# Graph network on one core: a convolution's input scale from a bound on the weights, and the next pass's parts made block by block in a second buffer

## What was changed

The scale of passes 2, 3 and 5 comes from an upper bound on their input: GpSimd takes the positive part of the weights, TensorE sums its columns with a matrix of ones during the first block of pass 1 (two layers) and of pass 4 (one), and VectorE forms the bound and the scale in a few small instructions. The maximum over the blocks and its hand-over through TensorE are gone. As soon as a block of a pass has its relu (now written to a work buffer, not to `G`), its two parts for the next pass are made, into a second buffer in the memory of `G` for passes 2 and 5. TensorE starts block 0 of the next pass without the `weigh` of the last block of the pass before, which moves to tile 6 of that block 0. The residual of the last pass is read again block by block into two buffers, and the bias is added to it ahead of the product.

```diff
-    parts = take(PARTS * TILES * D, FP16).rearrange("p (k t f) -> p k t f", k=PARTS, t=TILES)
+    parts_flat = take(PARTS * TILES * D, FP16)
     OVER = at[0]
     w1 = take(HID)
     w2 = take(HID).rearrange("p (k f) -> p k f", k=4)
     gel = take(HID).rearrange("p (k f) -> p k f", k=4)
-    G = take(TILES * D).rearrange("p (t f) -> p t f", t=TILES)
+    G_flat = take(TILES * D)
+    G = G_flat.rearrange("p (t f) -> p t f", t=TILES)
+    parts_in = [v.rearrange("p (c k t f) -> p c k t f", c=BLOCKS, k=PARTS, t=BT)
+                for v in (parts_flat, G_flat.bitcast(FP16))]
+    w_pos = w1[:, 0:2 * D].rearrange("p (l f) -> p l f", l=2)
+    x_old = arena[:, OVER + 2 * D:OVER + 2 * D + 2 * BW].rearrange("p (b t f) -> p b t f", b=2, t=BT)
...
+    def parts_of(p):
+        return parts_in[1 if p in (2, 5) else 0]
+    def scale_of(p):
+        return scales[:, 1:2] if p == 3 else scales[:, 0:1]
+    def part_block(p, c, k):
+        return parts_of(p)[:, ds(c, 1), k, :, :].rearrange("p a t f -> p (a t f)")
...
-        sp.wait_ge(s_parts, 4 * BLOCKS)
+        sp.wait_ge(s_agg, 2 * 3 * BLOCKS)
...
-        sp.wait_ge(s_parts, 6 * BLOCKS)
         sp.wait_ge(s_x3d, 16 * BLOCKS)
-        for c in range(BLOCKS):
-            sp.dma_start(G[:, blk(c), :], x3v[:, blk(c), :]).then_inc(s_gx, 16)
...
+        for c in range(BLOCKS + 2):
+            if c >= 2:
+                b = c - 2
+                e = min((b + 1) * BT, TILES - 1)
+                sp.wait_ge(s_g, 4 * BLOCKS + b + 2)
+                sp.dma_start(out_v[:, b * BT:e, :], x_old[:, b % 2, 0:e - b * BT, :]).then_inc(s_fin[b % 2], 16)
+            if c < BLOCKS:
+                if c >= 2:
+                    sp.wait_ge(s_fin[c % 2], 16 * (c // 2))
+                sp.dma_start(x_old[:, c % 2, :, :], x3v[:, c * BT:(c + 1) * BT, :]).then_inc(s_xo[c % 2], 16)
...
+        pool.wait_ge(s_w, 16 * 12)
+        pool.tensor_scalar(w_pos, wmat[:, 0:2, :], 0.0, None, ALU.max).then_inc(s_pos, 1)
...
+        def resplit(p, s):
+            act.wait_ge(s_scale, s)
+            for c in range(BLOCKS):
+                n = BLOCKS * p + c + 1
+                act.wait_ge(s_g, BLOCKS * (p - 2) + c + 1 + 1)
+                act.activation(part_block(p, c, 0), rest[:, 1, :], ACT.Copy, scale=scale_of(p)).then_inc(s_hi, 1)
+                act.wait_ge(s_r1, n)
+                act.activation(part_block(p, c, 1), rest[:, 1, :], ACT.Copy, scale=LOW_SCALE).then_inc(s_parts, 1)
...
-        for l in range(3):
-            act.wait_ge(s_agg, 2 * BLOCKS * (l + 1))
-            split(l + 1, 1, l == 0)
+        act.wait_ge(s_agg, 2 * BLOCKS)
+        split(1, 1, True)
+        resplit(2, 1)
+        resplit(3, 1)
...
-        passes = [0]
-        def gcn(p, l, scaled):
-            def weigh(c):
-                pe.wait_ge(s_aggT, (BLOCKS * p + c) * 2 + 4)
-                pe.wait_ge(s_u, BLOCKS * (p - 1) + c + 1)
-                for q in range(BT):
-                    last = pe.matmul(pflat[:, 4 * 512 + q * P:4 * 512 + (q + 1) * P], aggT[:, q * P:(q + 1) * P],
-                                     wmat[:, l, :], start=True, stop=True)
-                last.then_inc(s_y, 1)
-            aggregate(p, 0, reloaded=(p == 4))
+        def weigh(p, l, c):
+            pe.wait_ge(s_aggT, (BLOCKS * p + c) * 2 + 4)
+            pe.wait_ge(s_u, BLOCKS * (p - 1) + c + 1)
+            for q in range(BT):
+                last = pe.matmul(pflat[:, 4 * 512 + q * P:4 * 512 + (q + 1) * P], aggT[:, q * P:(q + 1) * P],
+                                 wmat[:, l, :], start=True, stop=True)
+            last.then_inc(s_y, 1)
+        def column_sums(n, layers):
+            pe.wait_ge(s_pos, n)
+            for l in range(layers):
+                last = pe.matmul(psum[:, 7, l * D:(l + 1) * D], ones, w_pos[:, l, :], start=True, stop=True)
+            last.then_inc(s_cs, 1)
+        def gcn(p, l, at_first):
+            def first_block(tt):
+                if tt == Y_AT:
+                    at_first()
+            aggregate(p, 0, first_block, reloaded=(p == 4))
             with pe.Fori(1, BLOCKS) as c:
-                aggregate(p, c, lambda tt: weigh(c - 1) if tt == Y_AT else None)
-            weigh(BLOCKS - 1)
-            if l < scaled:
-                m = passes[0]
-                passes[0] += 1
-                pe.wait_ge(s_st, SCALE_STEPS * m + 1)
-                pe.transpose(psum[0:1, 7, 0:P], peak, ident).then_inc(s_sp, 1)
-                pe.wait_ge(s_st, SCALE_STEPS * m + SCALE_STEPS)
-                pe.matmul(psum[:, 7, 256:258], ones[0:1, :], top_bits, start=True, stop=True).then_inc(s_sp, 1)
+                aggregate(p, c, lambda tt: weigh(p, l, c - 1) if tt == Y_AT else None)
         pe.wait_ge(s_w, 16 * 12)
         pe.wait_ge(s_self, 2)
-        for l in range(3):
-            gcn(l + 1, l, 2)
+        gcn(1, 0, lambda: column_sums(1, 2))
+        gcn(2, 1, lambda: weigh(1, 0, BLOCKS - 1))
+        gcn(3, 2, lambda: weigh(2, 1, BLOCKS - 1))
+        weigh(3, 2, BLOCKS - 1)
...
+        gcn(4, 0, lambda: column_sums(2, 1))
+        gcn(5, 1, lambda: weigh(4, 0, BLOCKS - 1))
+        weigh(5, 1, BLOCKS - 1)
...
+        bound_steps = [0]
+        def bound_step(ins):
+            bound_steps[0] += 1
+            ins.then_inc(s_st, 1)
+            dve.wait_ge(s_st, bound_steps[0])
         def static_scale():
-            dve.memset(scales[:, 0:1], LN_SCALE).then_inc(s_scale, 1)
-            link(dve.tensor_scalar(dinv_out, dinv, 1.0 / LN_SCALE, None, ALU.mult))
+            link(dve.tensor_scalar(dinv_out[:, 0, :], dinv, 1.0 / LN_SCALE, None, ALU.mult))
+        def bound_scales(n, layers):
+            dve.wait_ge(s_cs, n)
+            cols = slice(0, layers)
+            sums = psum[:, 7, 0:layers * D].rearrange("p (l f) -> p l f", l=layers)
+            bound_step(dve.tensor_reduce(column_most[:, cols], sums, AX.X, ALU.max))
+            bound_step(dve.tensor_reduce(bias_most[:, cols], brow[:, cols, :], AX.X, ALU.max))
+            bound_step(dve.tensor_scalar(bias_most[:, cols], bias_most[:, cols], 0.0, None, ALU.max))
+            for l in range(layers):
+                bound_step(dve.scalar_tensor_tensor(out=bound[:, l:l + 1], in0=column_most[:, l:l + 1],
+                                                    scalar=bound[:, 0:1] if l else LN_MOST,
+                                                    in1=bias_most[:, l:l + 1], op0=ALU.mult, op1=ALU.add))
+            bound_step(dve.tensor_scalar(bound[:, cols], bound[:, cols], LEAST_TOP, None, ALU.max))
+            bound_step(dve.tensor_scalar(power.bitcast(I32)[:, cols], bound.bitcast(I32)[:, cols], EXPONENT, None,
+                                         ALU.bitwise_and))
+            bound_step(dve.tensor_scalar(scales.bitcast(I32)[:, cols], power.bitcast(I32)[:, cols], -1.0,
+                                         float((127 + 127 + TOP_POWER) << 23), ALU.mult, ALU.add))
+            bound_step(dve.tensor_scalar(unscale[:, cols], power[:, cols], 2.0 ** -TOP_POWER, None, ALU.mult))
+            for l in range(layers):
+                last = dve.tensor_scalar(dinv_out[:, l + 1, :], dinv, unscale[:, l:l + 1], None, ALU.mult)
+            last.then_inc(s_scale, 1)
+            dve.wait_ge(s_scale, n)
         def gcn(p, l, final):
...
-                if final:
+                if p == 3:
                     dve.tensor_tensor(G[:, blk(c), :], G[:, blk(c), :], v, ALU.add).then_inc(s_g, 1)
-                    if p == 3:
-                        dve.wait_ge(s_g, n + 1)
-                        norm_start(2, c, looped=True)
-                else:
-                    dve.scalar_tensor_tensor(out=G[:, blk(c), :], in0=v, scalar=0.0, in1=d, op0=ALU.max,
-                                             op1=ALU.mult).then_inc(s_g, 1)
                     dve.wait_ge(s_g, n + 1)
-                    dve.tensor_reduce(block_top[:, ds(c, 1)], G[:, blk(c), :], AX.XY, ALU.max).then_inc(s_bt, 1)
-            if final:
-                return
...
-            scale_step(dve.tensor_reduce(peak, block_top, AX.X, ALU.max))
...
+                    norm_start(2, c, looped=True)
+                elif not final:
+                    m = BLOCKS * (p + 1) + c + 1
+                    dve.wait_ge(s_parts, m - 1)
+                    dve.scalar_tensor_tensor(out=rest[:, 1, :].rearrange("p (t f) -> p t f", t=BT), in0=v, scalar=0.0,
+                                             in1=d, op0=ALU.max, op1=ALU.mult).then_inc(s_g, 1)
+                    dve.wait_ge(s_g, n + 1)
+                    dve.wait_ge(s_hi, m)
+                    dve.scalar_tensor_tensor(out=rest[:, 1, :], in0=rest[:, 1, :], scalar=scale_of(p + 1),
+                                             in1=part_block(p + 1, c, 0), op0=ALU.mult, op1=ALU.subtract)\
+                        .then_inc(s_r1, 1)
+        def last_pass():
+            for c in range(BLOCKS):
+                n = BLOCKS * 4 + c + 1
+                dve.wait_ge(s_y, n)
...
+                x = x_old[:, c % 2, :, :]
```

(131 more changed lines are left out.)

## The computation

```
def _L1_gnn_ref(x, edge_index, dropout, W1, b1, W2, b2, W3, b3):
    ...
    dinv = jax.lax.rsqrt(jnp.maximum(deg, 1.0))
    norm = dinv[src] * dinv[dst]
    def gcn(h, W, b):
        h = h @ W
        msg = h[src] * norm[:, None]
        agg = jax.ops.segment_sum(msg, dst, num_segments=n)
        return agg + b
    h = jax.nn.relu(gcn(x, W1, b1))
    h = jax.nn.relu(gcn(h, W2, b2))
    return gcn(h, W3, b3)
```

## Baseline

| | us |
|---|---|
| median of 3 runs | 1556.8 (1555.15 to 1558.57) |
| the profiled execution's own time | 1555.21 |
| span of the profiled execution | 1553.4 |
| TensorE matmuls busy | 1317.1 (85%) |
| VectorE busy | 1023.1 (66%) |
| ScalarE busy | 534.9 (34%) |
| mean of one: scale of a block, line 1318 | 0.825 |
| mean of one: bias of a block, line 1321 | 0.826 |
| mean of one: relu of a block, line 1331 | 0.827 |
| mean of one: high part of a block, line 607 | 0.804 |
| mean of one: difference of a block, line 1209 | 0.874 |
| one low part of a block, line 611 | 0.74 |
| one `weigh` of a block inside a pass, line 859 | 1.11 |

### One profiled run, no edit

One profiled execution on the slowest core, in us unless ns is written; L12 is line 12 of the kernel. 1 busy time (PEld: TensorE's weight loads), 2 busy tenths in 40 slices (PEclk: granted clock), 3 DMA queues, 4 the chain that ended last, 5 costly groups with the idle time before them and its releaser, 6 DMA issues.

```text
span 1553.4 us, 21998 instructions
## 1 busy us (share of the span) xinstructions
PE 1317.1 (85%) x6097; PEld 757.1 (49%) x6097; DVE 1023.1 (66%) x3309; ACT 534.9 (34%) x990; POOL 73.0 (5%) x64
## 2 busy tenths in 40 slices
PE   1766767688895979989599999998999999759797
PEld 1221111156554757657355555555555555447575
DVE  8899888844554342344388878885888888653422
ACT  6455767632225010010343334452344433330100
POOL 5000000001112000000200000000000000020000
PEclk9997555589998989989799999999999999879899
DMA  2000000033540000010614333350333332750010
GB/s 52 1 0 1 1 1 1 0 137 123 194 173 19 0 0 1 0 43 0 136 30 80 79 80 67 66 112 22 67 67 80 76 73 44 315 213 0 20 40 24
DMA packets 196337, 94.72 MB, mean 61 GB/s; under 512 B 165048, under 2 KB 189855, under 8 KB 196255
## 3 DMA queue, kind: packets, MB, share of 16 engines
q1 hardware_dynamic: 196254, 93.82, 22.4%
HBM read 27.49 MB, written 25.36 MB: 34 GB/s over the span
## 4 chain that ended last, share of the span: by engine, by line
PE 69%; DVE 19%; issue 5%; DVEq 3%; ACT 3%; DMA 1%; SPq 0%; POOL 0%; ACTq 0%; POOLq 0%
PE psum L770 26%; PE psum L931 18%; PE psum L921 18%; DVE adjacency L1142 7%; DVE arena L1115 4%; PE psum L859 2%; DVEq L1142 2%; PE psum L788 1%; DVEq L1131 1%; PE psum L800 1%; PE psum L794 1%; PE psum L902 1%; DVE arena L1243 1%; DVE arena L1241 1%; ACT arena L626 1%
## 5 line engine op out<-in xcount | busy, mean ns | idle before, releaser
L770 PE MATMUL psum<-adjacency,arena 128*128 (+1 forms) x3000 | 438.6, 305 | 46.4 <-ACT arena L611 16.1
L770 PEld LDWEIGHTS psum<-adjacency,arena 128*128 128x128 f16 x3000 | 294.4, 100 | 180.1 <-issue 50.3
L921 PE MATMUL psum<-arena 128*128 (+1 forms) x800 | 319.6, 501 | 1.5 <-ACT arena L678 1.5
L931 PE MATMUL psum<-adjacency,arena 128*128 128x400 f32 x800 | 315.3, 503 | 3.5 <-DVE adjacency L1415 3.5
L726 PE MATMUL psum<-arena 125*128 125x500 f16 x400 | 190.9, 529 | 87.8 <-DVE arena L1115 80.6
L1415 DVE CUSTOM_DVE_ANT_0 adjacency<-adjacency 128x400 f32<-128x400 f32 x400 | 225.0, 572 | 17.1 <-ACT adjacency L693 6.9
L1408 DVE CUSTOM_DVE_ANT_0 adjacency<-adjacency,psum 128x400 f32<-128x400 f16 x400 | 225.6, 566 | 7.1 <-PE psum L921 4.5
L693 ACT ACTIVATE adjacency<-adjacency,arena 128x400 f32<-128x400 f32 x400 | 209.4, 614 | 46.4 <-DVE arena L1432 46.4
L931 PEld LDWEIGHTS psum<-adjacency,arena 128*128 128x128 f32 x800 | 152.0, 191 | 123.0 <-issue 6.0
L921 PEld LDWEIGHTS psum<-arena 128*128 128x128 f32 x800 | 147.5, 189 | 111.2 <-issue 3.4
L579 ACT ACTIVATE arena<-psum 128x500 f16<-128x500 f32 x276 | 161.8, 588 | 100.4 <-PE psum L726 50.8
(11 more groups left out here) (160 smaller groups left out, 797.9 us busy)
## 6 DMA issues: line engine op xcount, KB each, us to landing
adjacency_by_src<-adjacency SPq DMA_DIRECT2D x5, 4000.0 KB, 12.7
adjacency<-adjacency_by_src SPq DMA_DIRECT2D x2, 8000.0 KB, 22.4
x_after_l<-arena SPq DMA_DIRECT2D x10, 320.0 KB, 4.8
arena<-x_after_l SPq DMA_DIRECT2D x10, 320.0 KB, 4.7
arena<-in_x SPq DMA_DIRECT2D x8, 320.0 KB
adjacency<-adjacency_by_src SPq DMA_DIRECT2D x1, 2400.0 KB, 10.9
adjacency<-adjacency_by_src SPq DMA_TRANSPOSE x80, 4.3
out<-arena SPq DMA_DIRECT2D x4, 320.0 KB
```

The source lines that it names most:

```text
L770: last = pe.matmul(psum[:, bank, 0:HALF], parts[:, k, tt, :], A[:, tt, ds(c * BW + h * HALF, HALF)], start=start, stop=stop)
L921: pe.matmul(psum[:, j % SBANKS, 0:SW], HT[:, j * P:(j + 1) * P], HT[:, ds(c * SW, SW)], start=True, stop=True).then_inc(s_s, 1)
L931: pe.matmul(psum[:, 5 + b, 0:SW], H[:, j, :], Z[b][:, j, :], start=(j == 0), stop=(j == TILES - 1))\
```

## Timing with the edit

The edit saved 2.4% of the run time.

The changed kernel takes 1519.52 us (median of 3 runs, 1518.07 to 1520.91) against 1556.8 before: 37.3 us less, a ratio of 0.976 with a 95% interval of 0.9738 to 0.9783. The forecast was 1519.

What follows compares the result with a forecast made beforehand. Inside a pass TensorE's matmuls were taken to bound the kernel, with standstills between passes. The terms summed as 1556.8 - 37.6 + 0.7 - 0.9 = 1519 us, range 1512 to 1528.

Steps and rivals of the forecast that it cites:

- The three passages: Passes 1 to 2, 2 to 3, 4 to 5: each becomes a 15.0 us block boundary, removing 12.9 + 11.7 + 13.0 = 37.6 us.
- the column sums: Three small products on TensorE, added for the bound, were to cost about 0.7 us.
- The last block's parts come in time: After its weigh they need some 5.7 us, while TensorE has 7.1 us of matmuls: no stall, 1.4 us reserve.
- The clock as a danger: Without pauses, half speed for one whole pass would add 69 us, giving 1588; little weight, slower overall 0.03.
- the end: The last block ends one 0.83 us operation earlier, its bias already in the residual; 0.9 us less in the sum.

## Looking back

### Why the prediction was right, and where it was off

The main cause: at three places, from pass 1 to 2, 2 to 3 and 4 to 5, TensorE stood still for 11.4 us, but for 2.3 us of short products, because the next input's scale needed the maximum over all blocks, and its parts needed the scale. The change closes these gaps. From the last matmul of pass 1 to the end of pass 2's first block it took 27.9 us before and 14.97 after, with a pause of 0.11.

- **The three passages become ordinary block boundaries** (37.6 us forecast, less 0.7 for the column sums). This held: passes 1 to 3 lost 24.2 us and passes 4 to 5 lost 12.7, together 36.9, with the column sums in them. Of the 37.6, some 34.3 us are standstill and 7.0 the slow first blocks (16.45, 15.24 and 16.59 us against 13.76); 3.7 us go back for the weigh (the product with the layer's weights) and the boundary that block 0 now holds.
- **What in the change brings it.** With the bound alone, one buffer and the parts made after the pass, the kernel took 1544.45 us, 11.9 below before: the standstill fell only to 7.0 us, since the join, the weigh, the operations up to the last relu, the first difference and the first low part remained in it. With the second buffer and the parts block by block as well, but the last weigh still at the end of its pass, it took 1523.37, another 21.1; the last pass's residual read block by block, with its bias added ahead, is in that figure too and was not taken apart. Moving that weigh into the next pass gave the last 3.9 by the medians, 3.2 by the lengths of the three passages in the traces. The bound is what allows the others, and the smaller part of the time.
- **The last block's parts come in time** (1.4 us to spare were forecast). They came 5.6 us after the weigh, TensorE wanted them after 7.1, and no matmul waited, so 1.5 us were to spare.
- **The clock as a danger.** The way to a slower kernel was a clock that stays at half speed when the pauses are gone. The opposite holds here: before, the granted clock was 0.50 (1.2 GHz) over the first 3.3 and 3.5 us behind the first and the third standstill, 0.56 on average over 3.5 us behind the second, and 1.00 (2.4 GHz) again later; after, it is 1.00 throughout all three passages. Filling two stretches of the old standstill with products that nobody reads brought the first blocks from 16.45, 15.24 and 16.59 us to 13.76, 13.58 and 13.76, and the kernel to 1552.18 us, 4.2 faster, though the standstills remained, at 11.1, 12.4 and 11.1 us. The Trainium skill, page "TensorE: Matmul & The Clock Gate", section "What's actually happening", says it in that order: the default state is throttled, and activity releases the throttle; this trace agrees, 0.50 behind a standstill and 1.00 where there is none.
- **The column sums cost about 0.7 us.** They show as 0.44 us in pass 1 and 0.22 in pass 4.
- **The step that was mis-sized is the end** (0.9 us, one bias operation less). From the last block's first join to the end of the span it took 11.06 us before and 9.56 after, 1.5 less: the bias operation with its gap, 0.85, a final store that landed in 3.9 us instead of 4.25, and smaller hand-overs. Against it, a block of the last pass takes 15.05 us where it took 14.98, 0.3 in all, as its join starts 0.06 us later after the matmuls; why was not tried. The net is 1.2; the forecast had no term for the store or for the longer blocks.

The stretch ahead of pass 1, in which the change only makes two operations some 0.16 us shorter, was 1.9 us longer in the profiled execution of after than in that of before. So the spans differ by 36.0 us where the medians differ by 37.3, and neither figure tests the sum to better than a microsecond or two.

### What to carry to other kernels

Where a stage waits for a number taken from all of the data, ask for a bound that is known early; then ask what else still stands between the last result and the first product, because the dependency that was removed may be a third of the gain, as here, and a single buffer and the order of one engine's program most of the rest. Count a gap with its aftermath: each 11.4 us standstill cost 1.5 to 2.8 us more in the block behind it. A slow stretch can also hide the next wait: with the first block of pass 5 back at full speed, TensorE waited 1.3 us for a residual's reload that had been hidden before. Work that belongs to the end of one stage can be moved behind the first products of the next, if the time until its result is wanted is counted in matmuls first.

### What the runs showed of the hardware

A scale given as a constant is cheaper than one read from SBUF. For the same 128x640 fp32 to fp16 copy on ScalarE, the lines of the kernel after show both forms: line 629 with a constant, line 640 with a scale of one value per partition; and on VectorE the difference with a constant (line 1240) and with a scale from SBUF (line 1393). Groups of the kernel after, from the start of pass 1 on (busy, mean ns of one, idle before):

```profile
L629 ACT ACTIVATE arena<-arena 128x640 f16<-128x640 f32 x10 | 7.4, 736 | 0.3
...
L640 ACT ACTIVATE arena<-arena 128x640 f16<-128x640 f32 x15 | 12.4, 828 | 190.2 <-DVE arena L1389 190.2
```

```profile
L1240 DVE SCALAR_TENSOR_TENSOR arena<-arena 128x640 f32<-128x640 f32 x10 | 8.3, 827 | 12.8 <-ACT arena L629 12.8
...
L1393 DVE SCALAR_TENSOR_TENSOR arena<-arena 128x640 f32<-128x640 f32 x15 | 13.3, 885 | 15.6 <-ACT arena L640 15.6
```

That is 92 ns on ScalarE and 58 ns on VectorE for each instruction. The Trainium skill, page "ScalarE: Activation LUTs", section "What ACT_TABLE_LOAD costs", gives about 93 ns for each such operand of an ACTIVATE, and this trace agrees on ScalarE with 92. The first parts of pass 1 show the same between the two kernels, as the change also made that scale a constant: the high part took 0.83 us before and 0.74 after, the difference 0.89 and 0.82.

What a pause did to the granted clock, as these traces show it: with a pause of 1.1 us between two passes and the weigh behind it, it read 1.00 at all three passages. Behind a standstill of 7.0 us, which TensorE's weigh broke for 1.4 us, it read 0.50, as behind the one of 11.4 us. In between, one and the same pause went both ways: in the kernel with unread products, TensorE was busy for 0.3 of the 1.8 us between its two groups of them, at each of the three places, and the 18 products behind took 2.6 us at a clock of 1.00 at two places and 4.2 us at a mean clock of 0.60 at the third.
